# Second stage of a graph network with experts: one edge product of 512 columns in place of two of 256, and its two halves added to the row in turn

## The chip, the cores and the metric

The kernel runs on one core of a Trainium2 chip. The metric is the device time of one execution in microseconds (us); lower is better. The engines are called PE (TensorE, with PEld for its loads of weights), DVE (VectorE), ACT (ScalarE), POOL (GpSimd) and SP (SyncE, which here issues DMAs).

## The reference, cut to what matters

Two layers follow each other over 6250 nodes of 256 features and 100000 edges sorted by destination. Each layer is a graph step and a step of experts, both added to x.

```python
def _L0_gnn_ref(x, edge_row, edge_col, edge_val, weight_l, bias_l, weight_r, bias_r):
    h = x @ weight_l
    msgs = edge_val[:, None] * h[edge_col]
    agg = jax.ops.segment_sum(msgs, edge_row, num_segments=N)
    return agg + bias_l + x @ weight_r + bias_r
...
x = x + _L0_gnn_ref(_layernorm(x), src, dst, edge_weight, ...)
x = x + _L0_ffn_ref(_layernorm(x)[None], ...)[0]   # 8 experts, three layers each, weighted by a softmax
x = x + _L1_gnn_ref(_layernorm(x), src, dst, edge_weight, ...)
x = x + _L1_ffn_ref(_layernorm(x)[None], ...)[0]
```

## The kernel before

The program has three stages. The first (to about 410 us of the profiled span) makes the table h, the part of x that does not depend on edges, and lists of edges sorted into fixed slots. The second (415 to 1920 us), which alone is changed, finishes the first graph step, runs the eight experts of `_L0_ffn_ref` and makes the table of the next graph step. The third does the second graph step and its experts.

In the second stage the nodes lie in 49 tiles of 128 rows, and the tiles in groups: one tile, then twelve groups of four. `row(g, k)` is the row block of tile k of group g; it lies in `acc`, `part` or `xn`. The edges come in 196 slots s of U = 4 columns of 128 edges. Four slots belong to a tile t, and the first and last of them also feed a neighbour, so a slot has one or two tiles (`node_tiles`, L1270). For each slot:

- POOL gathers four blocks of 128 rows of h into `got`, a ring of three (L1322). It waits for `lower_messages` of the slot three earlier.
- ACT multiplies them by the edge weights (L1382), waits until PE is done with the slot two earlier, and writes a rounded copy, the upper half `mhi` (L1388).
- DVE makes the one-hot matrix `hot` of edge against node (`one_hot`, L1589) and the remainder `mlo`, that is `got` less `mhi` (`lower_messages`, L1595).
- PE adds hot.T @ mhi and hot.T @ mlo into the PSUM bank of the tile (`edges`, L1487 and L1488): 256 columns each, both with the same stationary operand, in the first half of bank 6 or 7.
- When a tile has all its edges (`edges_end`), DVE adds the bank to the row (L1709), takes mean and variance (L1711 to L1715), and goes on.

Between the edge products PE runs the experts of the group before, step by step: `layer(0)`, `layer(1)` (L1311 to L1313, products of 512 columns) and `outputs` (the same lines, 256 columns), for a step every two slots, and small products through bank 3 (`make_bank`: transposes L1534 and L1558, logits L1541, bias L1551, the next table L1563). ACT applies relu (L1404) and rounds (L1409), DVE makes the remainder `hlo` (L1601), adds an expert's output to the row (L1618) and the bias (L1669). Every engine runs its own list of instructions in order, and these lists are written out by slot: for DVE in slot s `add_out`, `one_hot(s + 1)`, `lower_half`, `lower_messages(s + 1)`, the row of a finished tile, and then what belongs to a group. A group turns over every 16 slots: its fourth tile is followed by the normalisation (L1623 to L1727), the first tile of the next by the logits, the second by the end of the experts of the group before (L1742 to L1761) and the bias of the next (L1669).

PE may start a bank anew for tile t only after the row of tile t - 2 was added (`s_sum`).

Of the kernel before, what the change touches and what calls it, by code (L numbers as in the profile page):

```python
# [9 lines left out]
F32R = mybir.dt.float32r  # L10
# [3 lines left out]
ALU = mybir.AluOpType  # L14
# [3 lines left out]
P = 128  # L18
N_NODES = 6250
D = 256  # L20
# [12 lines left out]
U = 4  # L33
# [47 lines left out]
def build(nc, x, src, dst, wgt, wl, wr, bl, br, gw, gbr, w1, b1, g1, be1, m1, v1,  # L81
          w2, b2, g2, be2, m2, v2, wo, bo, lw, lb, rw, rb, mw1, mb1r, mw2, mb2, out):
    ctx = ExitStack()
    with ctx:
# [5 lines left out]
        def sem(name):  # L90
            taken.append(nc.alloc_semaphore(name))
            return taken[-1]
# [31 lines left out]
        bank = [ctx.enter_context(nc.psum_tensor(f"bank{i}", [P, 512], F32)) for i in range(8)]  # L124
# [1002 lines left out]
        with ExitStack() as c3, nc.Block() as block:  # L1127
            def sb3(name, shape, dt=F32):
                return c3.enter_context(nc.sbuf_tensor(f"f_{name}", shape, dt))
# [5 lines left out]
            s_prod = sem("f_prod")  # L1135
            s_accin = sem("f_accin")
            s_sum = sem("f_sum")
            s_stats = sem("f_stats")
            s_aggr = sem("f_aggr")
            s_var = sem("f_var")  # L1140
# [44 lines left out]
            lbs = sb3("lbs", [P, D])  # L1185
            iota_f = sb3("iota_f", [P, 2 * P])
            got = sb3("got", [P, RING0, U, D])
            mhi = sb3("mhi", [P, 2, U, D], F32R)
            mlo = sb3("mlo", [P, 2, U, D], F32R)
            hot = sb3("hot", [P, 2, U, 2 * P], F32R)  # L1190
            stats = sb3("stats", [P, GS, 6])
            stats4 = sb3("stats4", [P, GS, 6])
# [29 lines left out]
            def edges_end(t):  # L1222

                return min(t * U + U + 1, EGROUPS)

            def width(g):
                return WIDTHS[g]

            def tile(g, k):
                return FIRST_TILE[g] + k  # L1230
# [18 lines left out]
            for g in range(NG):  # L1249
                pairs = range((width(g) + 1) // 2)  # L1250
                last = g == NG - 1
# [18 lines left out]
            def node_tiles(s):  # L1270

                t, r = divmod(s, U)
                pairs = ((t - 1, 0), (t, P)) if r == 0 else ((t, 0), (t + 1, P)) if r == U - 1 else ((t, 0),)
                return [(q, at) for q, at in pairs if 0 <= q < NTILES]

            def tile_bank(t):
                return bank[6 + t % 2][:, 0:D]

            def out_tile(k):
                return bank[4 + k // 2][:, (k % 2) * D:(k % 2) * D + D]  # L1280
# [4 lines left out]
            def row(g, k):  # L1285
                return store[g % 3][:, k, :]
# [89 lines left out]
            def _(act):  # L1376
# [34 lines left out]
                def read_bank(i):  # L1411
                    _, what, g, j = USES[i]
                    w = pair_width(g, j)
                    if what == "turn":
                        act.wait_ge(s_made, i + 1)
                        if g:
                            act.wait_ge(s_xlo, g)
                        nc.scalar.activation(pair_of(xraw, j, w), turned(w), ACT.Copy).then_inc(s_free, 1)
                    elif what == "gateT":
                        act.wait_ge(s_made, i + 1)  # L1420
                        n = width(g) * P
                        nc.scalar.activation(gateT[:, 0:n], bank[3][0:EXPERTS0, 0:n], ACT.Copy).then_inc(s_free, 1)
                    elif what == "turn4":
                        act.wait_ge(s_made, i + 1)
                        act.wait_ge(s_wlo, NPIECE)
                        nc.scalar.activation(pair_of(x4, 0, w), turned(w), ACT.Copy).then_inc(s_free, 1)
                    elif what == "prod":
                        act.wait_ge(s_made, i + 1)
                        nc.scalar.activation(behind(j, w).bitcast(F32R),
                                             bank[3][:, 0:w * D].rearrange("p (k d) -> p k d", d=D),  # L1430
                                             ACT.Copy).then_inc(s_upper, 1)
# [42 lines left out]
            def _(pe):  # L1474
                def edges(s):
                    for t, at in node_tiles(s):

                        if t >= 2 and s == t * U - 1:
                            pe.wait_ge(s_sum, t - 1)
                    pe.wait_ge(s_hot, s + 1)  # L1480
                    pe.wait_ge(s_mlo, s + 1)
                    for u in range(U):
                        for t, at in node_tiles(s):
                            begins = u == 0 and s == max(t * U - 1, 0)
                            ends = u == U - 1 and s + 1 == edges_end(t)
                            lhs = hot[:, s % 2, u, at:at + P]
                            nc.tensor.matmul(tile_bank(t), lhs, mhi[:, s % 2, u, :], start=begins, stop=False)  # L1487
                            last = nc.tensor.matmul(tile_bank(t), lhs, mlo[:, s % 2, u, :], start=False, stop=ends)  # L1488
                    last.then_inc(s_prod, 1)

                def layer(l, n):
# [32 lines left out]

                def make_bank(i):
                    _, what, g, j = USES[i]
                    w = pair_width(g, j)
                    if i:
# [38 lines left out]
                for s in range(SLOTS):  # L1567
                    if s in AT[0]:
                        layer(0, AT[0][s])
                    if s < EGROUPS:  # L1570
                        edges(s)
                    if s in AT[3]:
                        outputs(AT[3][s])
                    if s in AT[1]:
                        layer(1, AT[1][s])
                    if s in USE_AT:
                        make_bank(USE_AT[s])

            @block.vector
            def _(dve):  # L1580
# [103 lines left out]
                for s in range(SLOTS):  # L1684
# [12 lines left out]
                    if s + 1 in FFN:  # L1697
                        g = FFN.index(s + 1)
# [4 lines left out]
                    for g in range(NG):  # L1703
                        for k in range(width(g)):
                            t = tile(g, k)
                            if edges_end(t) == s:
                                dve.wait_ge(s_prod, s)
                                dve.wait_ge(s_accin, g * 16 + 16)
                                nc.vector.tensor_tensor(row(g, k), tile_bank(t), row(g, k), ALU.add).then_inc(s_sum, 1)  # L1709
                                dve.wait_ge(s_sum, t + 1)  # L1710
                                nc.vector.bn_stats(stats[:, k, :], row(g, k)).then_inc(s_stats, 1)  # L1711
                                dve.wait_ge(s_stats, t + 1)
                                nc.vector.bn_aggr(mean[:, t, :], stats[:, k, :]).then_inc(s_aggr, 1)
                                dve.wait_ge(s_aggr, t + 1)
                                nc.vector.tensor_scalar(var[:, t:t + 1], mean[:, t, 1:2], LN_EPS, None, ALU.add).then_inc(s_var, 1)  # L1715
                    if s - 1 in READY:
                        g = READY.index(s - 1)
                        t, w = tile(g, 0), width(g)
# [18 lines left out]
                    if s in DONE:  # L1737
                        g = DONE.index(s)
                        t, w = tile(g, 0), width(g)
                        dve.wait_ge(s_out, OUTS[(g + 1) * EXPERTS0])  # L1740
                        for k in range(w):
                            last = nc.vector.bn_stats(stats4[:, k, :], row(g, k))  # L1742
                        last.then_inc(s_stats4, 1)
                        dve.wait_ge(s_stats4, g + 1)
                        for k in range(w):
                            last = nc.vector.bn_aggr(mean[:, t + k, :], stats4[:, k, :])
# [3 lines left out]
                    if s - 1 in DONE:  # L1750
                        g = DONE.index(s - 1)
                        t, w = tile(g, 0), width(g)
# [42 lines left out]
        with ExitStack() as c4, nc.Block() as block:  # L1795
# [9 lines left out]
            s_sum = sem("n1_sum")  # L1805
# [217 lines left out]
            def _(act):  # L2023
# [3 lines left out]
                for s in range(SLOTS):  # L2027
# [31 lines left out]
                    if s in WEIGHT_SLOTS:  # L2059
                        i = WEIGHT_SLOTS.index(s)  # L2060
                        if i < 4:
                            act.wait_ge(s_wt, 112)
                        else:
                            act.wait_ge((s_wt2, s_wt3)[i - 4], 16)
                        upper, _, raw, _ = PIECES[LOAD_ORDER[i]]
                        nc.scalar.activation(upper, raw, ACT.Copy).then_inc(s_wup, 1)
# [276 lines left out]
```

## Time and profile before

| what | value |
| --- | --- |
| time, median of 3 runs | 3248.63 us (3247.61 to 3253.06) |
| time of the profiled execution | 3241.34 us |
| its span | 3239.5 us |
| busy: PE, DVE, ACT, POOL | 2820.8, 2160.7, 1522.7, 1932.5 us |
| mean granted clock of TensorE | 0.934 |

Busy times are those of the whole span. A matmul's record lasts longer than the time to the start of the next one, since they overlap; how fast PE goes is read from start to start.

### The profile page before, as it was taken

The page shows a single profiled execution, that of the slowest core. Times are in us where ns is not written, and L with a number is a line of the kernel's source. Part 1 is how long each engine was busy: PE and PEld are TensorE (multiplying, and loading weights), DVE is VectorE, ACT ScalarE, POOL GpSimd, SP SyncE. Part 2 cuts the span into 40 slices and gives each one's busy share as a digit, 9 for nine tenths or more (in the row PEclk, how much of TensorE's full clock was granted, in tenths as well). Part 3 has the DMA queues.
Part 4 walks back from the last instruction along what each step waited for, and adds up shares of the span by engine and source line. Part 5 has one row for each costly group of instructions (what it writes and reads, how often), then busy time and mean ns, then how long its engine had stood idle before and what let it go on. Part 6 is the DMA issues. An engine that isn't in the chain of part 4 may idle for free. (4 is left out here: it accounts for less than half of the span.)

```text
span 3239.5 us, 53462 instructions
## 1 busy us (share of the span) xinstructions
PE 2820.8 (87%) x18949; PEld 2544.9 (79%) x18949; DVE 2160.7 (67%) x5008; ACT 1522.7 (47%) x3146; POOL 1932.5 (60%) x1692
## 2 busy tenths in 40 slices
PE   5899736899999999999999955899998999899999
PEld 5789626788888888888888845788888888788888
DVE  8888554677777777677777546656665666666662
ACT  4477455787788788787877520011111111111111
POOL 0455477777667666777774017666666666666650
PEclk9999857899999999999999977899999999999999
DMA  2143452233323323332332037676776777667750
GB/s 68 7 91 76 105 171 84 80 92 101 97 86 100 100 87 100 95 103 82 100 103 68 20 105 206 173 183 182 181 180 164 183 182 186 179 173 182 181 148 14
DMA packets 241570, 390.22 MB, mean 120 GB/s; under 512 B 43258, under 2 KB 114834, under 8 KB 241042
## 3 DMA queue, kind: packets, MB, share of 16 engines
q0 software_dynamic: 163072, 310.24, 36.8%
q1 hardware_dynamic: 77940, 74.90, 7.3%
q8 instruction: 153, 2.51, 0.3%
q10 hardware_dynamic: 288, 1.61, 0.1%
q14 instruction: 117, 0.96, 0.1%
HBM read 343.43 MB, written 43.19 MB: 119 GB/s over the span
## 5 line engine op out<-in xcount | busy, mean ns | idle before, releaser
L1322 POOL DMA_INDIRECT f_got<-h_tab,list_cols x784 | 956.5, 1220 | 381.3 <-issue 240.7
L1983 POOL DMA_INDIRECT n_got<-h_tab,edge_cols x784 | 803.1, 1024 | 410.8 <-issue 217.3
L2035 ACT ACTIVATE n_hrh<-bank 128x512 fp32r<-128x512 f32 (+1 forms) x208 | 119.3, 573 | 1069.0 <-remote 587.3
L1601 DVE TENSOR_TENSOR f_hlo<-edge_cols,f_hhi 128x1024 fp32r<-128x1024 f32 (+1 forms) x208 | 241.7, 1162 | 328.0 <-ACT f_hhi L1409 268.9
L2084 PE MATMUL bank<-n_got,n_hot_h 128*128 128x256 f32 x1168 | 354.6, 304 | 73.4 <-issue 42.2
L1487 PE MATMUL bank<-f_mhi,f_hot 128*128 128x256 f32 x1168 | 327.4, 311 | 65.1 <-DVE f_mlo L1595 64.0
L1404 ACT ACTIVATE edge_cols<-bank,f_shf,f_scl 128x512 f32<-128x512 f32 (+1 forms) x416 | 295.9, 745 | 162.6 <-PE bank L1313 111.5
L1382 ACT ACTIVATE f_got<-f_got,list_cols 128x256 f32<-128x256 f32 x784 | 332.7, 496 | 62.0 <-DMA f_got<-h_tab,list_cols 61.7
L2086 PE MATMUL bank<-n_got,n_hot_l 128*128 128x256 f32 x1168 | 341.8, 293 | 16.9 <-issue 16.3
L2085 PE MATMUL bank<-n_got,n_hot_h 128*128 128x256 f32 x1168 | 342.4, 293 | 14.7 <-issue 14.7
L2186 DVE TENSOR_SCALAR n_hot_h<-list_cols,rel_f,edge_cols 128x256 fp32r<-128x256 f32 (+1 forms) x784 | 250.8, 387 | 154.5 <-DMA acc<-acc_tab 111.6
L2213 DVE SCALAR_TENSOR_TENSOR n_hrl<-bank,n_hrh 128x512 fp32r<-128x512 f32 (+1 forms) x208 | 136.3, 655 | 281.8 <-ACT n_hrh L2035 211.8
L1488 PE MATMUL bank<-f_mlo,f_hot 128*128 128x256 f32 x1168 | 315.5, 301 | 0.0
L1487 PEld LDWEIGHTS bank<-f_mhi,f_hot 128*128 128x128 f32 x1168 | 244.4, 209 | 82.0 <-issue 77.3
L2084 PEld LDWEIGHTS bank<-n_got,n_hot_h 128*128 128x128 f32 x1168 | 233.5, 200 | 85.7 <-issue 60.1
L380 POOL DMA_INDIRECT list<-runs,off_i x98 | 163.0, 1663 | 219.9 <-DVE off_i L739 100.9
L1388 ACT ACTIVATE f_mhi<-f_got 128x1024 fp32r<-128x1024 f32 x196 | 207.8, 1060 | 124.6 <-PE bank L1488 107.0
L2085 PEld LDWEIGHTS bank<-n_got,n_hot_h 128*128 128x128 f32 x1168 | 234.0, 200 | 22.6 <-issue 20.7
L1595 DVE TENSOR_TENSOR f_mlo<-f_got,f_mhi 128x1024 fp32r<-128x1024 f32 x196 | 238.8, 1218 | 18.5 <-ACT f_mhi L1388 17.1
L2086 PEld LDWEIGHTS bank<-n_got,n_hot_l 128*128 128x128 f32 x1168 | 234.0, 200 | 21.2 <-issue 21.1
L1488 PEld LDWEIGHTS bank<-f_mlo,f_hot 128*128 128x128 f32 x1168 | 245.4, 210 | 4.7 <-issue 0.5
L2186 DVE TENSOR_SCALAR n_hot_l<-list_cols,rel_f,edge_cols 128x256 fp32r<-128x256 f32 (+1 forms) x784 | 246.1, 391 | 0.0
(327 smaller groups left out, 7501.9 us busy)
## 6 DMA issues: line engine op xcount, KB each, us to landing
f_got<-h_tab,list_cols POOLq DMA_INDIRECT x784
n_got<-h_tab,edge_cols POOLq DMA_INDIRECT x784
h_tab<-acc SPq DMA_DIRECT2D x37, 128.0 KB
edge_cols<-in_w SPq DMA_DIRECT2D x16, 256.0 KB
xn<-acc_tab SPq DMA_DIRECT2D x8, 512.0 KB
n_rows<-acc_tab SPq DMA_DIRECT2D x8, 512.0 KB
out_rows<-n_rows SPq DMA_DIRECT2D x8, 512.0 KB
acc<-in_x SPq DMA_DIRECT2D x4, 896.0 KB
```

The lines of the kernel that those rows point to most:

```text
L1322: nc.gpsimd.indirect_dma_start(got[:, s % RING0, u, :], None, h_tab[0], bass.IndirectOffsetOnAxis(gidx0[:, s * U + u:s * U + u + 1], 0), b ...
L1382: last = nc.scalar.activation(got[:, s % RING0, u, :], got[:, s % RING0, u, :], ACT.Copy, scale=w0_f[:, c:c + 1])
L1404: nc.scalar.activation(rl[:, m, 0:w], bank[(i + m) % 3][:, 0:w], ACT.Relu, bias=shf[:, l, e, m:m + 1], scale=scl[:, l, e, m:m + 1]).then_i ...
L1487: nc.tensor.matmul(tile_bank(t), lhs, mhi[:, s % 2, u, :], start=begins, stop=False)
L1488: last = nc.tensor.matmul(tile_bank(t), lhs, mlo[:, s % 2, u, :], start=False, stop=ends)
L1595: nc.vector.tensor_tensor(mlo[:, s % 2, :, :], got[:, s % RING0, :, :], mhi[:, s % 2, :, :].bitcast(F32), ALU.subtract).then_inc(s_mlo, 1)
L1601: nc.vector.tensor_tensor(hlo[l][:, :, 0:w], rl[:, :, 0:w], hhi[l][:, :, 0:w].bitcast(F32), ALU.subtract).then_inc(s_lo[l], 1)
L1983: nc.gpsimd.indirect_dma_start(got[:, s % RING, u, :], None, h_tab[1], bass.IndirectOffsetOnAxis(gidx[:, s * U + u:s * U + u + 1], 0), bou ...
L2084: nc.tensor.matmul(tile_bank(t), w_h, m_h, start=begins, stop=False)
L2085: nc.tensor.matmul(tile_bank(t), w_h, m_l, start=False, stop=False)
L2086: last = nc.tensor.matmul(tile_bank(t), w_l, m_h, start=False, stop=ends)
L2186: last = nc.vector.tensor_scalar(table[:, s % 2, u, 0:n], iota_f[:, 0:n], rel_n[:, c:c + 1], weight[:, c:c + 1], ALU.is_equal, ALU.mult)
```

## The change

`mhi` and `mlo` become the two halves of each 512-wide block of one tile, `both`; ACT and DVE write the same numbers as before into these halves. For a column of edges and a tile PE issues one product of 512 columns into the whole bank, where it issued two of 256 into the first half of it. The sum over the upper halves then stands in columns 0 to 255, that over the lower halves in 256 to 511. DVE adds the first half to the row, waits for that (new semaphore `s_part`), and adds the second.

```diff
-            mhi = sb3("mhi", [P, 2, U, D], F32R)
-            mlo = sb3("mlo", [P, 2, U, D], F32R)
+            both = sb3("both", [P, 2, U, 2 * D], F32R)
+            mhi, mlo = (both[:, :, :, a:a + D] for a in (0, D))
...
             def tile_bank(t):
-                return bank[6 + t % 2][:, 0:D]
+                return bank[6 + t % 2]
...
-                            nc.tensor.matmul(tile_bank(t), lhs, mhi[:, s % 2, u, :], start=begins, stop=False)
-                            last = nc.tensor.matmul(tile_bank(t), lhs, mlo[:, s % 2, u, :], start=False, stop=ends)
+                            last = nc.tensor.matmul(tile_bank(t)[:, :], lhs, both[:, s % 2, u, :], start=begins, stop=ends)
...
-                                nc.vector.tensor_tensor(row(g, k), tile_bank(t), row(g, k), ALU.add).then_inc(s_sum, 1)
+                                nc.vector.tensor_tensor(row(g, k), tile_bank(t)[:, 0:D], row(g, k), ALU.add).then_inc(s_part, 1)
+                                dve.wait_ge(s_part, t + 1)
+                                nc.vector.tensor_tensor(row(g, k), tile_bank(t)[:, D:2 * D], row(g, k),
+                                                        ALU.add).then_inc(s_sum, 1)
```

On DVE, the list from the end of a group's fourth tile on (slots are not marked in it; L1709 is the row's sum). Before:

```order
L1595 TENSOR_TENSOR f_mlo<-f_got,f_mhi 128x1024
L1709 TENSOR_TENSOR acc<-bank6,acc 128x256
L1711 BN_STATS f_stats<-acc 128x6
L1713 BN_AGGR f_mean<-f_stats 128x2
L1715 TENSOR_SCALAR f_var<-f_mean 128x1
L1618 SCALAR_TENSOR_TENSOR xn<-bank4,f_gate,xn 128x256 x2
L1618 SCALAR_TENSOR_TENSOR xn<-bank5,f_gate,xn 128x256 x2
L1589 TENSOR_TENSOR f_hot<-f_iota_f,rel_f 128x1024
L1601 TENSOR_TENSOR f_hlo1<-edge_cols,f_hhi1 128x1024
```

The same place of the changed kernel; from L1709 on its line numbers are two or three higher.

```order
L1709 TENSOR_TENSOR acc<-bank6,acc 128x256
L1711 TENSOR_TENSOR acc<-bank6,acc 128x256
L1714 BN_STATS f_stats<-acc 128x6
L1716 BN_AGGR f_mean<-f_stats 128x2
L1718 TENSOR_SCALAR f_var<-f_mean 128x1
L1618 SCALAR_TENSOR_TENSOR xn<-bank4,f_gate,xn 128x256 x2
L1618 SCALAR_TENSOR_TENSOR xn<-bank5,f_gate,xn 128x256 x2
L1589 TENSOR_TENSOR f_hot<-f_iota_f,rel_f 128x1024
L1601 TENSOR_TENSOR f_hlo1<-edge_cols,f_hhi1 128x1024
L1595 TENSOR_TENSOR f_both<-f_got,f_both 128x4x256
```

One addition stands more before everything that follows; nothing else has moved. DVE has 49 instructions more in all, one for each tile.

On PE, the start of a slot with two tiles, behind the bias products of a group's turn (L1551). Before:

```order
L1551 MATMUL bank3<-xn,f_gateT 128x256 x2
L1487 MATMUL bank7<-f_mhi,f_hot 128x256
L1488 MATMUL bank7<-f_mlo,f_hot 128x256
L1487 MATMUL bank6<-f_mhi,f_hot 128x256
L1488 MATMUL bank6<-f_mlo,f_hot 128x256
```

The same place of the changed kernel, from the last product of `layer(0)` on:

```order
L1314 MATMUL bank1<-f_xhi,f_wlo0 128x512
L1488 MATMUL bank7<-f_both,f_hot 128x512 x4
L1551 MATMUL bank3<-xn,f_gateT 128x256 x2
L1488 MATMUL bank7<-f_both,f_hot 128x512
L1488 MATMUL bank6<-f_both,f_hot 128x512
```

Each pair of products is one product; the places of all others between them are the same. Before, the stage issues 1168 such pairs.

## Rows read from the trace of the kernel before

**Rows 1.** Windows of all engines: start:end, length, busy us (instructions), clock, DMA.

```profile
500.00:620.00 120.00, 84.38 (x517) 78.83 (x518) 59.18 (x101) 78.72 (x155) 83.81 (x74) 0.79 0.27 81
980.00:1100.00 120.00, 112.87 (x689) 100.33 (x688) 87.55 (x150) 96.95 (x153) 82.47 (x70) 0.97 0.32 97
```

**Rows 2.** Waits of PE, 620 to 1780 us: total us, times, longest.

```profile
PE bank L1551 <- DVE part L1669: 12.2, 4, 3.5
PE bank L1551 <- DVE xn L1669: 11.2, 4, 3.5
PE bank L1551 <- DVE acc L1669: 10.5, 3, 3.5
PE bank L1487 <- DVE f_mlo L1595: 8.7, 12, 1.1
```

**Rows 3.** Timeline of PE, edge products: start, length, then the instruction.

```profile
1002.79 0.28 PE L1487 MATMUL bank<-f_mhi,f_hot 128*128 128x256 f32 x1
...
1003.75 0.28 PE L1487 MATMUL bank<-f_mhi,f_hot 128*128 128x256 f32 x1
```

**Rows 4.** Timeline of PE, products of 512 columns of `layer` in two stretches.

```profile
1000.20 0.40 PE L1311 MATMUL bank<-f_xhi,f_whi 128*128 128x512 f32 x1
...
1001.38 0.40 PE L1313 MATMUL bank<-f_xhi,f_wlo 128*128 128x512 f32 x1
...
1009.85 0.39 PE L1313 MATMUL bank<-f_hhi,f_wlo 128*128 128x512 f32 x1
...
1011.92 0.39 PE L1313 MATMUL bank<-f_hhi,f_wlo 128*128 128x512 f32 x1
```

**Rows 5.** Timeline of PE, the first products behind fp32 work of `make_bank`.

```profile
986.41 0.48 PE L1311 MATMUL bank<-f_xhi,f_whi 128*128 128x512 f32 x1
986.73 0.39 PE L1312 MATMUL bank<-f_xlo,f_whi 128*128 128x512 f32 x1
...
991.79 0.47 PE L1487 MATMUL bank<-f_mhi,f_hot 128*128 128x256 f32 x1
992.10 0.28 PE L1488 MATMUL bank<-f_mlo,f_hot 128*128 128x256 f32 x1
```

**Rows 6.** Timeline of DVE around a fourth tile; in brackets idle time before.

```profile
1008.00 1.23 DVE L1601 TENSOR_TENSOR f_hlo<-edge_cols,f_hhi 128x1024 fp32r<-128x1024 f32 x1 [2.89 <-issue]
...
1010.28 0.42 DVE L1709 TENSOR_TENSOR xn<-bank,xn 128x256 f32<-128x256 f32 x1
1010.74 0.43 DVE L1711 BATCH_NORM_STATS2 f_stats<-xn 128x6 f32<-128x256 f32 x1
...
1015.44 1.22 DVE L1595 TENSOR_TENSOR f_mlo<-f_got,f_mhi 128x1024 fp32r<-128x1024 f32 x1
```

**Rows 7.** Timeline of PE behind that fourth tile.

```profile
1016.80 0.36 PE L1487 MATMUL bank<-f_mhi,f_hot 128*128 128x256 f32 x1 [0.72 <-DVE f_mlo L1595]
```

**Rows 8.** Timeline of DVE and PE behind the next group's first tile.

```profile
1041.95 1.22 DVE L1595 TENSOR_TENSOR f_mlo<-f_got,f_mhi 128x1024 fp32r<-128x1024 f32 x1
...
1042.97 0.28 PE L1488 MATMUL bank<-f_mlo,f_hot 128*128 128x256 f32 x1
1043.32 0.36 PE L1487 MATMUL bank<-f_mhi,f_hot 128*128 128x256 f32 x1
```

**Rows 9.** Timeline of DVE and PE behind the second tile.

```profile
1072.04 0.69 DVE L1669 TENSOR_TENSOR xn<-bank,xn 128x512 f32<-128x512 f32 x1
...
1072.78 0.66 PE L1551 MATMUL bank<-xn,f_gateT 8*128 8x256 f32 x1 [3.53 <-DVE xn L1669]
```

**Rows 10.** Timeline of DVE behind a third tile.

```profile
989.64 1.22 DVE L1595 TENSOR_TENSOR f_mlo<-f_got,f_mhi 128x1024 fp32r<-128x1024 f32 x1
```

**Rows 11.** Windows around two drops of the clock, columns as in Rows 1.

```profile
963.60:967.10 3.50, 3.50 (x18) 3.50 (x19) 2.77 (x3) 1.19 (x3) 3.19 (x2) 0.52 0.00 0
1073.00:1079.80 6.80, 6.80 (x28) 5.96 (x28) 3.73 (x4) 3.22 (x6) 6.04 (x3) 0.50 0.13 39
```

**Rows 12.** Waits of DVE, 620 to 1780 us: total us, times, longest.

```profile
DVE f_hlo L1601 <- ACT f_hhi L1409: 190.1, 89, 3.2
```

More of the change, by code:

```diff
@@ L1137, in build @@
             s_sum = sem("f_sum")
+            s_part = sem("f_part")
             s_stats = sem("f_stats")
```

## The prediction

> **What bounds the kernel now.** Only the second stage changes, so I read first the table of busy time by windows there. In a steady stretch PE is busy for 112.9 of 120 us at a granted clock of 0.97, ACT for 97, DVE for 88 and POOL for 82; in the stage's beginning, while the first small group runs its experts, PE is busy for 84 of 120 us at 0.79 [rows 1]. So from about 620 us on PE sets the pace, but not alone: some 7 us in 120 it waits. The chain of the whole execution cannot be read for this (it follows the last work through the third stage), so the second view is the waits of PE. They come back with every group of four tiles, some 110 us apart (two turns of a group stand at 963.60 and 1073.00 [rows 11]), at the same places of the list: 11 times the bias product L1551 waits for DVE's L1669, 33.9 us together, and 12 times the edge product for DVE's `mlo`, 8.7 us [rows 2]. At these places the timeline of DVE shows whether DVE itself had been idle. At a fourth tile it had waited 2.89 us before the `hlo` at 1008.00; behind that it works without any idle time to the `mlo` that starts at 1015.44 and on, and the row's sum L1709 stands within that stretch [rows 6]. PE takes up its edge product 0.15 us after that `mlo` ends (1015.44 + 1.22), having been idle for 0.72 us [rows 7]. So there DVE's list, and not PE's, decides when PE goes on.
>
> **The change part by part.** *The product.* Two edge products of 256 columns start 0.120 us apart (8 starts from 1002.79 to 1003.75), so a pair takes 0.240 us [rows 3]. One of 512 columns, with operands of the same type, takes 0.236 us (5 starts from 1000.20 to 1001.38) or 0.230 (9 starts from 1009.85 to 1011.92) [rows 4]. I take 0.232: 0.008 us less for a pair, with 0.004 and 0.010 as bounds. Directly behind the fp32 products of `make_bank` the first edge product takes 0.31 us to the next start, so the first pair 0.43; a first product of 512 columns behind such work takes 0.32 [rows 5]. There 0.11 us is saved, twice in a group. In the stretches of half clock at a group's turn [rows 11] I count no saving; were one there, it would be a few hundredths of a us.
>
> The Trainium skill, TensorE: Matmul & The Clock Gate, section Back-to-back issue gap, gives the isolated gap between matmuls at the full clock as columns divided by 2.4 plus 2.5 ns. By that a pair takes 218 ns and one wide product 216, so that 2.6 ns is saved, and the estimate of the sum below would be some 3 us higher. The trace does not agree on the pair, which takes 240 ns, and the price above is the trace's.
>
> *Where the saving counts.* A group has 96 pairs (24 for a tile). I follow the work that ends last through one group's period, from the bias product behind a second tile to the next such product. Up to the wait before a fourth tile, PE leads; on its way lie 40 pairs, 8 of them at half clock, 2 of the others behind fp32 work: 30 x 0.008 + 2 x 0.11 = 0.46 us. From the fourth tile to the next first tile one slot of 8 pairs leads back into PE's part (the slot behind the wait is met by the next `hlo`, late on the same DVE list): 0.06 us. From the first to the second tile 16 pairs: 0.13 us. The remaining pairs end before one of the waits, and what they save PE waits longer. Together 0.6 us in a group, or 6.3 us over the ten and a half groups of the steady part (tiles 7 to 48).
>
> *The second addition.* It has the shape of the first, and its wait for the first has the form of the wait of L1711 for L1709: from start to start these are 0.46 us [rows 6]. Behind it are queued, on DVE, mean and variance, the additions of the experts' outputs, the one-hot, the `hlo` and the `mlo` of the next slot; PE waits for the last two. For each of the four tiles of a group I ask whether anything idle stands between the sum and what PE needs:
> - Fourth tile: nothing, and PE was waiting already [rows 6, 7]. Full price, 0.46 us.
> - First tile: PE's last product before the wait starts at 1042.97, the next at 1043.32, 0.23 us later than the pace, and 0.15 us after `mlo` ends (1041.95 + 1.22) [rows 8]. PE was late already, by DVE. Full price.
> - Second tile: PE was idle for 3.53 us before the bias product, which starts when DVE's L1669 ends (1072.04 + 0.69) [rows 9]. Full price.
> - Third tile: `mlo` ends at 990.86 [rows 10], PE takes it at 991.79 [rows 5], so with the same 0.15 us from end to start 0.78 us are free; the addition takes 0.46 and PE's own saving up to there some 0.15. Hidden, with 0.17 us left. If that cover is gone, the addition costs up to 0.46 us in each of 11 groups, 5 us.
>
> By the first six tiles, in the beginning of the stage, I count nothing: DVE is busy for only 59 of 120 us there [rows 1]. So the price falls due for 11 fourth, 10 first and 11 second tiles: 32 x 0.46 = 14.7 us.
>
> *What costs nothing.* ACT and DVE write the halves at a distance of 512 instead of next to each other, the same number of elements; the one-hot already writes 4 pieces of 128 at a distance of 256. No row shows `mlo` so; nothing speaks for a gain, and a tenth more on its 1.22 us, twice in each stretch, would be 0.24 us at each of the three places, up to 8 us in all. I take nothing. PE may reuse a bank after the second addition instead of the first, two slots later, some 12 us: hidden. POOL's gathers hang on `mlo`, which moves with the rest.
>
> *Sum.* 14.7 - 6.3 = 8.4 us. The profiled execution took 3241.34 us (span 3239.5 and 1.8 around it), so 3249.7 for its like. The median of the runs shown, 3248.63, lies 7.3 us above it; beside that I predict 3257.0 us. What a measurement of this kernel can tell from no change is about 0.2%, or 6.5 us.
>
> **The rivals.**
> - *Faster, PE's saving alone.* The DVE additions would have to vanish in DVE's idle time. For it speaks that DVE waits for ACT before `hlo` 89 times, 190 us together [rows 12], far more than 49 x 0.46 = 22.5 us. Against it: the places of these waits lie ahead of the row's sum or behind the product that PE needs, and three of four sums stand in a stretch without idle time. It decides if DVE's stretch behind the sum is shorter than PE's own way at all three places, which needs 0.72, 0.23 and 3.53 us more of PE work than there is. Then all pairs at full clock count: about 1060 x 0.008 + 22 x 0.11 = 11 us, 3237.7 us. Chance 0.12.
> - *No measurable change.* At the first tile PE is late by only 0.23 us [rows 8], by far the least of the three. If the additions there are met by slack in most periods, which one profile does not show, 22 x 0.46 = 10.1 us stand against a saving at the upper bound (0.010 us a pair, so 0.75 us in a group, 7.9): +2 us, 3251 us. Chance 0.30.
> - *The clock.* At a group's turn PE's wait for L1669 is followed by a stretch at half clock, 3.5 us in one turn and 6.8 in another [rows 11], and PE leads behind it. With 0.46 us more of waiting the long one could become the rule. Half of 3.3 us is lost in each turn that goes over; if half of the 11 do, 9 us: 3266 us. Chance 0.08.
> - *The forecast*, full price at three of four tiles and 0.6 us kept: 3257, own range 3251 to 3263. Chance 0.50.
>
> **How the numbers follow.** Slower by over 0.2% takes the clock and most of the forecast (0.08 + 0.43); within 0.2% the rest of it and the second rival (0.07 + 0.30); faster the first (0.12). The range from 3244 to 3270 leaves out the first rival and a little at the top, where clock and lost cover of the third tile meet.
>
> **What the profile would show.** Products of 512 columns in the edge line about 0.232 us apart from start to start, 1168 of them instead of 2336; 49 more additions on DVE of 0.42 us. PE's wait for `mlo` behind a fourth tile grows from 0.72 to about 1.6 us (0.46 of the addition, and 0.46 of PE's earlier arrival), that behind a first tile from 0.23 to about 0.8, that for L1669 from 3.5 to about 4.1; none behind a third. A group's period, some 110 us, grows by 0.8 us. Were the waits unchanged, the first rival would hold; were the periods longer by 1.5 us or more with the waits as said, it is the clock's stretches, to be read from the windows. What would make the prediction wrong is above all a pace of the wide edge product outside 0.230 to 0.236, since 1168 of them stand behind it: each 0.01 us is worth up to 11 us.

## The result, and the profile after

The changed kernel takes 3263.11 us (median of 11 runs, 3254.5 to 3268.7), the kernel before 3245.51 on the same chip: ratio 1.0055, 95% interval 1.004 to 1.007, so 13 to 23 us slower. The forecast was 8.4 us slower: the sign and the range held, the size was half of what came.

The profiled execution spans 3246.8 us. It is 7.3 us longer than the one of before, but the beginning of its second stage happened to be 8 us shorter (202 against 210 us from the first gather to the second group's first bias product); the steady turns of a group tell more. A turn runs from the first bias product L1551 of one group to that of the next. The timeline of PE after the change has these starts (columns: start, length, instruction); nine turns lie between the first and the last row:

```profile
725.48 0.48 PE L1551 MATMUL bank<-xn,f_gateT 8*128 8x256 f32 x1
837.69 0.48 PE L1551 MATMUL bank<-xn,f_gateT 8*128 8x256 f32 x1
...
1735.88 0.48 PE L1551 MATMUL bank<-xn,f_gateT 8*128 8x256 f32 x1
```

The same rows of the kernel before:

```profile
731.60 0.48 PE L1551 MATMUL bank<-xn,f_gateT 8*128 8x256 f32 x1
842.02 0.48 PE L1551 MATMUL bank<-xn,f_gateT 8*128 8x256 f32 x1
...
1729.40 0.48 PE L1551 MATMUL bank<-xn,f_gateT 8*128 8x256 f32 x1
```

Nine turns took 997.8 us and take 1010.4: 1.4 us more for each, where the forecast had 0.8. Eleven such turns make 15 us, within the 13 to 23 measured.

*The product* is as forecast. In the timeline of PE four products in a row show 1.09 us from the first start to the last end; less the 0.39 of the last record, three starts are 0.70 us, 0.233 us each. Over all of them, where one follows another without a wait, the median from start to start is 0.231 us.

```profile
1097.79 1.09 PE L1488 MATMUL bank<-f_both,f_hot 128*128 128x512 f32 x4
1098.72 1.89 PE L1563 MATMUL bank<-f_lws,f_x 128*128 128x256 f32 x8
1100.26 1.95 PE L1488 MATMUL bank<-f_both,f_hot 128*128 128x512 f32 x7
```

These rows stand behind a third tile, where PE does not wait: DVE's lower messages, below, ended at 1099.83, and PE took them at 1100.26 behind its own work L1563. In all nine turns the distance there is 0.42 or 0.43 us, where it was 0.93 before.

*DVE around a fourth tile*, which answers to [rows 6]: the second addition starts 0.45 us after the first, the statistics 0.46 us after that, and there is no idle time up to the lower messages at 1124.21. These last 1.22 us, as before, though they are now written at a distance of 512. The last row belongs to the third tile.

```profile
1118.60 0.42 DVE L1709 TENSOR_TENSOR acc<-bank,acc 128x256 f32<-128x256 f32 x1
1119.05 0.42 DVE L1711 TENSOR_TENSOR acc<-bank,acc 128x256 f32<-128x256 f32 x1
1119.51 0.43 DVE L1714 BATCH_NORM_STATS2 f_stats<-acc 128x6 f32<-128x256 f32 x1
...
1124.21 1.22 DVE L1595 TENSOR_TENSOR f_both<-f_got,f_both 128x1024 fp32r<-128x1024 f32 x1
...
1098.61 1.22 DVE L1595 TENSOR_TENSOR f_both<-f_got,f_both 128x1024 fp32r<-128x1024 f32 x1
```

*PE behind a fourth and a first tile, and behind a second.* In brackets the idle time; 0.72 has become 1.22 [rows 7], and 3.53 has become 3.95 [rows 9]. At the first tile idle time and lateness must be kept apart: 0.52 us idle behind the 0.39 us record of a product whose pace is 0.23 is a start 0.69 us late, where it was 0.23 [rows 8]. That is 0.46 more, the whole addition, and so it is in the other turns: before, PE took its product there 0.15 us behind the end of `mlo` and late in each of the nine turns (0.21 to 0.25 us, once 0.58), afterwards 0.69 to 0.73.

```profile
1125.58 0.70 PE L1488 MATMUL bank<-f_both,f_hot 128*128 128x512 f32 x2 [1.22 <-DVE f_both L1595]
...
1152.52 0.70 PE L1488 MATMUL bank<-f_both,f_hot 128*128 128x512 f32 x2 [0.52 <-DVE f_both L1595]
...
1069.39 2.00 PE L1551 MATMUL bank<-xn,f_gateT 8*128 8x256 f32 x4 [3.95 <-DVE xn L1669]
```

*Waits of PE*, 620 to 1780 us (total us, times, longest). Against [rows 2] the wait for L1669 has grown from 33.9 to 43.0 us over 11 times, that for the lower messages from 8.7 us in 12 times to 21.3 in 25. Of these 25, ten stand behind a fourth tile, ten behind a first, one in the first turn, and four of about 0.6 us two slots behind a third tile:

```profile
PE bank L1488 <- DVE f_both L1595: 21.3, 25, 1.6
PE bank L1551 <- DVE xn L1669: 16.4, 4, 4.3
...
PE bank L1551 <- DVE part L1669: 14.2, 4, 4.2
PE bank L1551 <- DVE acc L1669: 12.4, 3, 4.2
```

*The clock.* Behind the wait for L1669 PE ran at half clock (granted 0.50, the lower of its two levels) for 3.4 us in one turn and 6.8 in the next [rows 11]. After the change, windows laid on the stretches of three turns in a row (start:end, length, busy us of PE, PEld, DVE, ACT, POOL, granted clock, DMA) all show 6.8 us:

```profile
956.90:963.70 6.80, 6.35 (x16) 4.75 (x17) 4.40 (x5) 3.27 (x7) 5.54 (x3) 0.50 0.09 27
1069.40:1076.20 6.80, 6.80 (x19) 5.20 (x20) 3.94 (x4) 3.37 (x6) 6.00 (x3) 0.51 0.13 38
1182.10:1188.90 6.80, 6.57 (x17) 4.96 (x18) 4.18 (x5) 3.30 (x6) 5.76 (x3) 0.50 0.11 31
```

Of the nine turns, eight have the long stretch and one the short; before it was four and five. Sorted so (lengths are differences of the starts of L1551, the mean of each kind):

| turns with a stretch of | before | after |
| --- | --- | --- |
| 3.4 us | 110.27 us (5 turns) | 110.67 (1) |
| 6.8 us | 111.61 us (4 turns) | 112.47 (8) |

At the same stretch a turn is 0.4 to 0.9 us longer, about the forecast's 0.8. The long stretch itself adds 1.34 us to a turn, and four more turns have it: 5.4 of the 12.6 us. That is an argument from one profile each; the experiments test it.

In the kernel before, the two lengths take turns strictly, though the wait ahead of them is the same each time, 3.45 to 3.54 us. What differs is where the clock falls: in the long ones between 0.7 us before the end of the wait and 0.5 behind it, in the short ones 0.8 to 1.6 us behind it.

### The profile page after: what moved, and what is told of

Same layout as the page of the kernel before. It is cut to its first block and busy times, and to the rows that moved or that the text cites. A ratio compares the mean times of both kernels' runs of the same rounds, so it can differ in the third digit from the quotient of the medians.

```text
span 3246.8 us, 51175 instructions
## 1 busy us (share of the span) xinstructions
PE 2821.6 (87%) x17781; PEld 2472.4 (76%) x17781; DVE 2185.6 (67%) x5057; ACT 1523.7 (47%) x3146; POOL 1930.0 (59%) x1692
## 5 line engine op out<-in xcount | busy, mean ns | idle before, releaser
L1488 PE MATMUL bank<-f_both,f_hot 128*128 128x512 f32 x1168 | 349.1, 440 | 77.7 <-DVE f_both L1595 64.9
L1488 PEld LDWEIGHTS bank<-f_both,f_hot 128*128 128x128 f32 x1168 | 237.8, 210 | 153.8 <-issue 103.9
L1389 ACT ACTIVATE f_both<-f_got 128x1024 fp32r<-128x1024 f32 x196 | 207.6, 1059 | 116.5 <-PE bank L1488 102.4
L1595 DVE TENSOR_TENSOR f_both<-f_got,f_both 128x1024 fp32r<-128x1024 f32 x196 | 238.9, 1219 | 17.8 <-issue 10.9
L2125 PE MATMUL bank<-n_w2h,n_hrh 128*128 128x256 f32 x784 | 227.4, 290 | 9.6 <-issue 9.4
L2127 PE MATMUL bank<-n_w2l,n_hrh 128*128 128x256 f32 x784 | 226.1, 288 | 10.5 <-issue 10.5
```

What stands on the lines that cost most here:

```text
L1488: last = nc.tensor.matmul(tile_bank(t)[:, :], lhs, both[:, s % 2, u, :], start=begins, stop=ends)
L2125: nc.tensor.matmul(out_tile(k), hi_r, w2h[:, q, :], start=False, stop=False, skip_group_check=True)
L2127: nc.tensor.matmul(out_tile(k), hi_r, w2l[:, q, :], start=False, stop=False, skip_group_check=True)
```

## The experiments

Theory: DVE's longer list costs about what was forecast, and the rest is the clock. Rivals: the additions cost more than their 0.46 us; the wide product costs something by itself; the additions are met by slack. Ratios are to the kernel before on the same chip. Four kernels (the narrow one of 5, the one of 6, and in 7 those with second tiles only and with fourth and first tiles only) ran on a chip on which the kernel before took 3279 us instead of 3245, so their absolute times stand apart.

**1. Without the second addition.** The lower halves of the sums are left out.

```diff
-nc.vector.tensor_tensor(row(g, k), tile_bank(t)[:, 0:D], row(g, k), ALU.add).then_inc(s_part, 1)
-dve.wait_ge(s_part, t + 1)
-nc.vector.tensor_tensor(row(g, k), tile_bank(t)[:, D:2 * D], row(g, k), ALU.add).then_inc(s_sum, 1)
+nc.vector.tensor_tensor(row(g, k), tile_bank(t)[:, 0:D], row(g, k), ALU.add).then_inc(s_sum, 1)
```

> The changed kernel with the wide product, but only the first half of the bank is added to the row (the sum over the lower halves is left out). Theory, the second addition stands on DVE's list where PE waits for that list, and its longer wait lengthens the stretch at half clock: with it gone the PE saving alone is left, 0.6 us in a group, so 6 to 7 us below the kernel before (ratio about 0.998), the waits for the lower messages about as before (12 times, some 10 us, against 25 and 21), and the clock's drops at a group's turn again a mixture of 3.4 and 6.8 us. Rival, the wide product itself, or messages written in halves, cost the time: the ratio stays at 1.004 to 1.007, with the waits of the changed kernel.

Measured 3234.81 us, ratio 0.9959 (0.9941 to 0.9976). The wide product alone makes the kernel faster, so it has no price of its own. But between 0.9959 and 1.0055 lie 31 us (24 to 39), twice the 14.7 that the additions were to cost. The nine turns of the profile, 992.2 us here and 1010.4 in the changed kernel, differ by 18.2, some 22 for eleven. PE's wait for L1669 is back at 3.5 to 3.6 us at the longest, and stretches of 3.4 and 6.8 us are mixed again.

**2. Both additions, two narrow products.** The pair of 256-column products fills the two halves of the bank.

```diff
-last = nc.tensor.matmul(tile_bank(t)[:, :], lhs, both[:, s % 2, u, :], start=begins, stop=ends)
+nc.tensor.matmul(tile_bank(t)[:, 0:D], lhs, mhi[:, s % 2, u, :], start=begins, stop=False)
+last = nc.tensor.matmul(tile_bank(t)[:, D:2 * D], lhs, mlo[:, s % 2, u, :], start=False, stop=ends)
```

> The changed kernel, but with two products of 256 columns for each pair again, the upper one into the first half of the bank and the lower one into the second, and both additions. Theory of DVE's list: 32 additions at full price, 14.7 us, and up to 8 us by the clock, nothing saved on PE: ratio 1.005 to 1.008, slower than the changed kernel by 3 to 7 us. Rival, the wide product costs the time: ratio about 1.000.

Measured 3263.41 us, 1.0056 (1.0035 to 1.0076). The additions alone cost what the whole change costs. That the wide product saves 3 to 7 us where both additions stand did not show in the times; the interval is too wide to deny it. The nine turns do show it: 1016.7 us here, 1010.4 with the wide product, 6.3 less.

**3. The row's sum ahead of the lower messages**, in the changed kernel and in the kernel before. On DVE the block of L1709 to L1718 moves directly behind the next slot's one-hot:

```diff
                         one_hot(s + 1)
+                    for g in range(NG):
+                        for k in range(width(g)):
+                            t = tile(g, k)
+                            if edges_end(t) == s:
+                                ...
                     if s in AT[2]:
                         lower_half(1, AT[2][s])
...
-                    for g in range(NG):
-                        ...
```

> The changed kernel with the row's two additions, mean and variance moved in DVE's list to directly behind the one-hot of the same slot, ahead of the remainder of the experts' layer, where DVE waits for ACT (2.9 us at the fourth and first tile, 1.5 at the second). Theory of DVE's list: 1.3 us of the row's work of before and the 0.46 of the second addition leave the stretch for which PE waits; the waits behind a fourth and a first tile vanish (0.7 and 0.2 us of before), the one behind a second tile falls from 4.1 to about 2.2 to 2.5 us, 0.6 us of PE saving is kept: some 2.6 us in a group less than before, 28 us, ratio 0.989 to 0.994, a little less if the clock's drops do not shorten. Rival, the wide product costs the time: ratio above 1.000. Second rival, DVE is only the last of several that are late (ACT, POOL): within 0.2% of before.

> The kernel before with the row's one addition, mean and variance moved to the same early place. Theory of DVE's list: 0.7 us behind a fourth tile, 0.2 behind a first and 1.3 behind a second, 2.3 us in a group, 24 us: ratio 0.990 to 0.995, and 3 to 6 us slower than the wide product with the early sum, which has PE's saving. Rival, the place of the sum does not matter because other engines are as late: ratio about 1.000.

Measured 0.9944 (0.9917 to 0.9972) for the wide kernel, 3226.65 us: faster than both kernels. In it PE's wait for L1669 is 2.3 us at the longest, the stretches are mostly of 3.4 us, and the wait behind a first tile is gone in all but one turn. The wait behind a fourth tile was to vanish too and did not: it is 0.7 us, as in the kernel before. For the kernel before the expectation missed: 1.0015 (0.9997 to 1.0033). The wait for L1669 did shrink, to 2.6 to 2.9 us. What stands out against the gain is in the waits of DVE, 620 to 1780 us:

```profile
DVE xn L1618 <- remote: 9.3, 6, 3.4
DVE part L1618 <- remote: 6.9, 3, 3.1
DVE acc L1618 <- remote: 3.4, 1, 3.4
```

"remote" is a release that the trace puts down to nothing in this program. Before it was 1.3 us in all, in the wide kernel with the sum moved 2.6, here 19.6. ACT has such waits too, at L1404: 25.3 us here, 4.6 before, 3.2 in the wide one. Why they come here, and whether they alone take the gain back, is open; a second look is in 5.

**4. The wait for L1669 filled.** Just ahead of that wait PE gets 28 products of 256 columns with a zero matrix, which DVE writes once at the start; they go into the open bank, add zero, and cover some 3 us of PE's idle time. This was done to the changed kernel and to the kernel before.

```diff
+                    if what == "bias" and j and USES[i][0] + 1 < EGROUPS:
+                        pe.wait_ge(s_zero, 1)
+                        for _ in range(28):
+                            nc.tensor.matmul(tile_bank(node_tiles(USES[i][0] + 1)[0][0])[:, 0:D], zero[:, :],
+                                             iota_f[:, :].bitcast(BF16)[:, 0:D], start=False, stop=False)
```

> The changed kernel, with 28 products of 256 columns of a zero matrix added to the open bank just ahead of PE's wait for the freed bank 3 behind a second tile (11 places). They add zero and fill some 3 of the 4.2 us that PE is idle there. Theory (the missing 9 us of the result are the clock: after the longer wait PE always runs 6.8 us at half clock where it ran 3.4 or 6.8 before): the half-clock time of 620 to 1780 us falls from 64.9 to under 25 us, and the time by about half of what vanishes, 20 to 32 us, to 3231 to 3243 us (ratio 0.995 to 0.9995). What then stands between this kernel and the same filling of the kernel before is the forecast's 8 us, not 17. Rival (the stretches cost nothing since DVE paces the turn, or don't hang on that wait): ratio stays at 1.004 to 1.007.

> The kernel before, with the same 28 zero products at the same 11 places. Theory: half-clock time in 620 to 1780 us falls from 47.8 to under 25 us, the time by 12 to 24 us (ratio 0.9925 to 0.9965), and the distance between the two filled kernels is 6 to 11 us (0.002 to 0.0035). Rival (the clock has no part in the 17.6 us): whatever the filling does, it does to both, and the distance stays 15 to 20 us (0.0046 to 0.0062).

Measured 0.9969 (0.9953 to 0.9984), 3232.74 us, for the wide kernel; 0.9955 (0.994 to 0.997), 3229.20 us, for the narrow one. The half-clock time in 620 to 1780 us, the sum of the stretches, fell from 64.9 and 47.8 us to 3.4 in both. The distance of the two kernels fell from 0.0055 to 0.0014 (give or take 0.002), from 17.6 to about 4.5 us; 6 to 11 us had been expected between the two. The drop of 0.0041 is clear of its noise, about 0.0026. Windows of eight whole turns (columns as above) show it, here of the kernel before:

```profile
842.02:1729.40 887.38, 831.74 (x5089) 739.27 (x5088) 649.06 (x1096) 718.13 (x1129) 629.04 (x512) 0.98 0.31 96
```

The changed kernel:

```profile
837.69:1735.88 898.19, 832.35 (x4321) 695.14 (x4321) 663.71 (x1129) 718.26 (x1129) 626.45 (x513) 0.97 0.31 94
```

The kernel before, filled:

```profile
845.28:1715.61 870.33, 838.30 (x5313) 744.64 (x5312) 649.27 (x1097) 717.99 (x1129) 624.65 (x513) 1.00 0.32 98
```

The changed kernel, filled:

```profile
841.87:1716.45 874.58, 833.83 (x4546) 700.37 (x4545) 662.87 (x1129) 718.28 (x1129) 627.38 (x513) 1.00 0.32 97
```

Eight turns differ by 10.81 us with the clock's stretches in them and by 4.25 without. So 6.6 us of 10.8 are the clock, and DVE's list, less what the product saves, costs 0.53 us a turn. What is left of the wait shows that the filling did not hide the addition at the second tile: its full price is still there. In the wide kernel PE has the 28 products and waits behind them (L1558 and L1677 are the former L1551 and L1669):

```profile
1065.01 3.23 PE L1533 MATMUL bank<-f_iota_f,f_zero 128*128 128x256 bf16 x28
1069.11 1.13 PE L1558 MATMUL bank<-xn,f_gateT 8*128 8x256 f32 x4 [0.88 <-DVE xn L1677]
```

Over all turns:

```profile
PE bank L1558 <- DVE acc L1677: 3.2, 3, 1.1
PE bank L1558 <- DVE xn L1677: 2.9, 3, 1.1
PE bank L1558 <- DVE part L1677: 2.6, 3, 0.9
```

In the narrow one:

```profile
PE bank L1558 <- DVE part L1677: 1.4, 3, 0.5
PE bank L1558 <- DVE xn L1677: 1.3, 3, 0.5
PE bank L1558 <- DVE acc L1677: 1.3, 3, 0.5
```

8.7 us against 4.0 over nine times: 0.52 us each, 0.46 of the addition; the rest may be PE's earlier arrival.

**5. Filled, and the sum moved as in 3.** In both kernels.

> The changed kernel with the row's sum and statistics directly behind the next one-hot (as in the kernel of 0.9944), and the 28 zero products as well. If the half-clock stretches cost half their length, the 47.8 us left there give back up to 24 us: 3203 to 3222 us, ratio 0.987 to 0.993. If PE's waits take back what the clock gives (ACT and the gathers set the pace there), 0.993 to 0.996.

> The kernel before with the row's sum directly behind the next one-hot and the 28 zero products. If behind that move PE's own pace leads, the wide product's saving counts in full there (1060 pairs x 0.008 plus the starts behind fp32 work, 11 us): this kernel is 8 to 14 us slower than its wide sister (0.9927), 0.995 to 0.997. If the distance of the two kernels with the sum moved (1.0015 against 0.9944) came from the clock's stretches, it vanishes here: 0.992 to 0.994.

The wide one measured 0.9927 (0.9901 to 0.9954), 3219.57 us, the fastest of all. The narrow one 1.0046 (1.0011 to 1.0082): further from its sister than either theory expected. It again has 24.3 us of waits of DVE for "remote", 12 times, the wide one 7.4. At one place (682 to 689 us of its span) ACT stands still for 5.5 us, DVE for 3.6 at the start of that time, and PE for 3.3 from where DVE goes on; the trace shows nothing of the program that would end it. The half-clock time is 37.5 us here in eight stretches, one of them at this stop, against 6.8 in the wide one; at the 0.42 to 0.46 us that a us of half clock costs (worked out below) that is an estimated 13 to 14 of the 39 us between the two. So the miss of 3 does not come from the half clock behind the wait for L1669, which is filled here, and stays open beyond this.

**6. One dose of waiting more, in the kernel before.** DVE takes the statistics of the row twice at each second tile, nothing else.

```diff
+                                if k == 1:
+                                    nc.vector.bn_stats(stats[:, k, :], row(g, k)).then_inc(s_part, 1)
+                                    dve.wait_ge(s_part, g)
                                 nc.vector.bn_stats(stats[:, k, :], row(g, k)).then_inc(s_stats, 1)
```

> The kernel before, in which DVE takes the statistics of the row twice at each group's second tile (11 places that PE waits behind): one more instruction of 0.46 us there and nothing else. By the forecast's price alone: 11 x 0.46 = 5 us, ratio 1.0016, with short and long half-clock stretches in turn as before. With the clock: PE's wait for the freed bank 3 grows from 3.5 to 4.0 us, the 6.8-us stretch becomes the rule, and the 5 or 6 turns that go over cost 1.3 us each more: 11 to 13 us, ratio 1.0035 to 1.004.

Measured 1.0039 (1.002 to 1.0058): 13 us for 11 x 0.46 = 5 us of DVE work, as the expectation had it with the clock. The interval's lower end, 6.6 us, lies above the 5. The wait for the freed bank (one line later than before) is 4.2 us at the longest, and between 740 and 1660 us every stretch is one of 6.8 us:

```profile
PE bank L1552 <- DVE xn L1670: 14.8, 4, 4.2
PE bank L1552 <- DVE part L1670: 14.7, 4, 4.2
```

**7. The second addition by place**, in the changed kernel: only at third tiles (shown), only at second tiles (`k == 1`), only at fourth and first tiles (`k in (0, 3)`); the lower halves of the other sums are left out.

```diff
+if k == 2:
     nc.vector.tensor_tensor(row(g, k), tile_bank(t)[:, 0:D], row(g, k), ALU.add).then_inc(s_part, 1)
...
+else:
+    nc.vector.tensor_tensor(row(g, k), tile_bank(t)[:, 0:D], row(g, k), ALU.add).then_inc(s_sum, 1)
```

> The changed kernel with the second addition only at the third tile of each group (12 of 49 tiles); the lower halves of the other tiles' sums are left out. Forecast (hidden there, 0.17 us to spare): the same as the kernel without any second addition, 0.9959, so 0.994 to 0.9978, and no wait of PE for the product's lower messages behind a third tile. Rival (every addition costs its share of the 31 us between 1.0055 and 0.9959, 0.63 us each): 12 x 0.63 = 7.6 us more, 0.9982.

> The changed kernel with the second addition only at each group's second tile; the lower halves of the other tiles' sums are left out. Against the kernel without any second addition (0.9959): 11 x 0.46 = 5 us by the forecast's price, 0.9975; with the clock up to 9 us more, 1.0002. The half-clock time of 620 to 1780 us decides: near 48 for the first, near 65 for the second.

> The changed kernel with the second addition only at each group's fourth and first tiles; the lower halves of the other tiles' sums are left out. Against 0.9959: 21 x 0.46 = 9.7 us by the forecast's price, 0.9989, with the wait for the freed bank 3 and the half-clock time as without the additions (some 3.5 us, 48 to 58 us). Rival (the two waits for the lower messages are met by slack, and only the second tile counts): 0.996.

Measured 0.9959 (0.9941 to 0.9977), 0.9989 (0.9972 to 1.0006) and 0.9977 (0.9956 to 0.9998), against 0.9959 without any. The third tiles cost nothing that can be seen, though some 8 us could hide in the two intervals. The second tiles cost some 10 us, between the 5 of the addition and the 14 with the clock; PE's wait for L1669 is up to 4.1 us there. The fourth and first tiles cost some 6 us where 9.7 were forecast; the interval holds both that and nothing.

The half-clock time, which was to decide, is 68 us with second tiles only, 58 without any addition and 48 with third tiles only. But it is 68 with fourth and first tiles only, too, where 48 to 58 were expected, so this sum does not tell the places apart. Nor do the three prices make up the whole: 0, 10 and 6 us are 16, not 31. The gap of 0.0048 is about as large as its noise, 0.005, and stays open.

## Why the prediction came out as it did

**What bounds the kernel** held: PE with DVE's list ahead of it at three places of a turn. All three waits grew, and directly behind the third tile PE still does not wait. Two of them grew by less than forecast, to 1.22 and not 1.6 us behind a fourth tile, to a start 0.69 and not 0.8 us late behind a first: the addition came in full, and the further growth by PE's earlier arrival did not come. With the wide product alone (experiment 1) the wait behind a fourth tile is 0.72 to 0.76 us, as before. Two slots behind a third tile a wait of about 0.6 us is new, in four of ten turns. Among the kernels with the row's sum in its old place only those with the addition at the third tile have it in the steady turns; experiment 7 sees no cost of it, and how it comes about is open.

**The product** held at 0.231 to 0.233 us. (By the prediction's formula a pair is 2.5 ns longer than a wide product, not 2.6, which changes nothing.) What it saves in a turn was forecast as 0.6 us. In the profiles nine turns show 5.6 us (experiment 1 against the kernel before, 992.2 against 997.8) and 6.3 (experiment 2), 0.6 to 0.7 a turn; the filled kernels leave 3 x 0.46 - 0.53 = 0.85. The times scatter around this, 13 us (8 to 19) in experiment 1 and nothing in experiment 2. So the size is right or somewhat low. In the beginning of the stage nothing was counted; from its first gather to the second group's first bias product the six profiled kernels with narrow products take 209 to 214 us and the eight with wide ones 202 to 212. A few us may lie there; that is not shown.

**The second addition** held as a price by place: 0.45 to 0.46 us in DVE's list, 0.50 more of idle time at the fourth tile, 0.46 at the first, and 0.52 at the second once the clock is out of it (experiment 4). The lower messages did not grow longer, so the up to 8 us that the prediction left at nothing stayed nothing. Net of what the product saves, a turn pays 0.53 us without the clock's stretches, where 0.8 was forecast; the timed 4.5 us of the two filled kernels stand beside the forecast's 8.4.

**The step that failed is the sum's silence on the clock.** It stood as a rival at 3266 us, 17.4 more than before, with a chance of 0.08, and 17.6 came: the longer wait for L1669 made the 6.8-us stretch the rule, and of the eight turns' 10.8 us it took 6.6. The forecast's own range ended at 3263; that the wider one, to 3270, held was not the sum's doing but came of taking this rival in. The working itself had the two facts side by side, a stretch that changes between 3.4 and 6.8 us from turn to turn and a wait ahead of it that was to grow. A wait that already gives now the one and now the other answer is near where the longer becomes the rule, and the growth belonged into the sum: 5 of 9 turns could go over, and 4 did.

What the stretches cost can be checked on rows at either clock: taking them away shortened eight turns by 17.1 us in the kernel before (40.8 us of half clock in them) and by 23.6 in the changed one (51.0 us). The Trainium skill, TensorE: Matmul & The Clock Gate, section HAM oscillation, takes half of the time at the low clock as lost; by that, as an estimate, it would be 20.4 and 25.5 us. The trace agrees to within a sixth, and lies below, perhaps because some of the slowed work stands ahead of waits.

**The other rivals.** The first (faster, the additions vanishing) needed DVE's list to be shorter than PE's way; moving the sum (experiment 3) takes the additions out of that stretch, and the wide kernel is then 0.9944, though PE still waits 0.7 us behind a fourth tile. The second (slack at the first tile) is denied by the traces: PE was late there in all nine turns of the kernel before, and the start is 0.46 us later in the changed one. The times cannot tell this: experiment 7 has 6 us for fourth and first tiles together, with nothing and 9.7 both in the interval.

## What to carry to other kernels

An instruction added ahead of a wait of PE costs more than its own length where the clock falls behind that wait: look in the trace whether the half-clock stretch there already changes in length from turn to turn, and if so put the longer one into the sum. Such a wait can be filled with products that add zero, which gave back more (0.9969 against 1.0055) than the whole change cost. Where a wider product makes extra work on another engine, its place in that engine's list can decide: behind the row's sum of each tile it cost 31 us, and with the sums moved ahead of the next slot's work the kernel was faster than before. The same move gave the narrow kernel nothing (1.0015), and why is open, so such a move has to be measured.

## What the runs showed of the hardware that was not expected

In the turns of a group the half-clock stretch at the wait for L1669 was 3.4 or 6.8 us long, with nothing between, and it went with the idle time of PE ahead of it. Over the traces of all kernels without filling, waits of 2.0 to 2.9 us were followed by the long one 8 times of 29 (17 short, 4 none), waits of 3.45 to 3.6 us 12 times of 26, and waits of 3.9 to 4.3 us 31 times of 34. In all of the 85 cases with a drop the length also went with the moment of the drop: long where the clock fell at most 0.7 us behind the end of the wait, short where it fell 0.8 us behind it or later.

Products of a zero matrix, 28 in 3.2 us, kept the clock up just as others do: the granted clock of the eight turns is 1.00 with them.
